# Attention maxima of two heads at once on the two halves of the PE array

## The edit

The stacks get 128 partitions, and a head of even number has its first four products in rows 0 to 63 and the other two, with the rows of the maximum, in rows 64 to 98. A head of odd number has its first four products in rows 64 to 127 and the rest in rows 0 to 34; its rows 35 to 63 are zeros in the query stack and anything finite in the key stack. The max matmul takes only the first four products, 64 rows, of the six; the maximum is thus that of a slightly rounded score, and cancels in the softmax. Consecutive max matmuls are of an even and an odd head. In the order of a step the two scores come first, then two maxima, the weighing, and two maxima. Each stack transfer is split in two, by even and odd heads (`term_rows` says where). The rows of ones and zeros come from a new input in DRAM, in six transfers on the sync queue during the stage before attention, in place of a fill from a tile of ones on ScalarE's queue.

```diff
@@ -806,8 +806,26 @@
 Q_TERMS = (0, 0, 1, 1, 0, 2)
 K_TERMS = (0, 1, 0, 1, 2, 0)
 TERMS = len(Q_TERMS)
-ROWS = TERMS * HD
 MROWS = 3
+
+
+
+MAIN = 4 * HD
+REST = (TERMS - 4) * HD
+MAIN_AT = [slice(0, MAIN), slice(MAIN, 2 * MAIN)]
+REST_AT = [slice(MAIN, MAIN + REST + MROWS), slice(0, REST + MROWS)]
+MROWS_AT = [slice(at.stop - MROWS, at.stop) for at in REST_AT]
+
+ALL_AT = [slice(0, REST_AT[0].stop), slice(0, P)]
+GAP = slice(REST_AT[1].stop, MAIN)
+
+
+def term_rows(t, odd):
+
+    first = MAIN_AT[odd].start + t * HD if t < 4 else REST_AT[odd].start + (t - 4) * HD
+    return slice(first, first + HD)
+
+
 HG = 4
 NG = AH // HG
 KT = SEQ // P
...
@@ -955,8 +971,10 @@
         if n >= 2:
             sp_.wait_ge(*scored)
     for kind, dst, base, part in (("q", S.qs, 0, Q_TERMS[t]), ("k", S.ks, HG * HD, K_TERMS[t])):
-        rows = S.qk_dram[slot, base:base + HG * HD, part, :].rearrange("(h r) c -> r h c", h=HG)
-        nc.sync.dma_start(dst[t * HD:(t + 1) * HD, slot, :, :], rows).then_inc(*S.stacked[slot].up(n, t, kind))
+        rows = S.qk_dram[slot, base:base + HG * HD, part, :].rearrange("(h two r) c -> two r h c", two=2, r=HD)
+        for odd in range(2):
+            nc.sync.dma_start(dst[term_rows(t, odd), slot, odd::2, :],
+                              rows[odd]).then_inc(*S.stacked[slot].up(n, t, kind, odd))
 
 
 def residual_and_values(nc, sems, ctx, K, io, mixed, srcT, S, V, src_mv, src_rstd, x1_dram, x1_saved):
...
@@ -1028,6 +1045,14 @@
                         sp_.wait_ge(*x1.at(b - 3))
                     nc.sync.dma_start(x[:, b % 3, :, :],
                                       xv[:, b * CPB:(b + 1) * CPB, :]).then_inc(*x_load[b % 3].up(b))
+                if (what, b) == ("load", 2):
+                    gap = io["gap_rows"]
+                    for slot in range(2):
+                        for kind, tile, at, odd, rows in (("ones", S.ks, MROWS_AT[0], 0, gap[0:MROWS, :]),
+                                                          ("both", S.ks, slice(MROWS_AT[1].start, MAIN), 1, gap),
+                                                          ("gap", S.qs, GAP, 1, gap[MROWS:, :])):
+                            nc.sync.dma_start(tile[at, slot, odd::2, :].bitcast(F32),
+                                              over_mid(rows, HG // 2)).then_inc(*S.filled.up(slot, kind))
                 if what == "residual":
                     c = slice(b * CPB, (b + 1) * CPB)
                     sp_.wait_ge(*x1.at(b))
...
@@ -1155,6 +1176,15 @@
 UNITS = [(n, q) for n in range(len(GROUPS)) for q in range(SB)]
 NU = len(UNITS)
 LEAD = KT + 4
+
+
+def max_at(k, i):
+
+
+    p, rest = divmod(k, 2 * CPB)
+    return 2 * p + i % 2, rest // 2, 2 * (rest % 2) + i // 2
+
+
 SPLIT_STEPS = 25
 
 
...
@@ -1185,11 +1215,12 @@
         scoring, weighing, ahead = 0 <= t < total, 0 < t <= total, 0 <= t + LEAD < total
         u, k = divmod(t, KT)
         mu, mk = divmod(t + LEAD, KT)
-        for half in range(2):
-            if scoring:
-                yield "score", u, k, half
-            if ahead:
-                yield "max", mu, mk, half
+        if scoring:
+            yield "score", u, k, 0
+            yield "score", u, k, 1
+        if ahead:
+            yield "max", mu, mk, 0
+            yield "max", mu, mk, 1
         if weighing:
             yield "weigh", *divmod(t - 1, KT), 0
         if ahead:
...
@@ -1267,7 +1298,7 @@
                     n, q = UNITS[u]
                     sp_.wait_ge(*rows_stored.at(u))
                     for h in range(HG):
-                        nc.sync.dma_start(qs[ROWS:ROWS + MROWS, n % 2, h, q * BLK:(q + 1) * BLK],
+                        nc.sync.dma_start(qs[MROWS_AT[h % 2], n % 2, h, q * BLK:(q + 1) * BLK],
                                           mrow[h * MROWS:(h + 1) * MROWS, u % 2, :]).then_inc(*max_row[u % 2].up(u, h))
                 if what == "save":
                     split_on_sync(nc, sp_, S, u, j)
...
@@ -1284,24 +1315,25 @@
                     if k == 0 and i == 0:
                         pe.wait_ge(*max_row[u % 2].at(u, HG - 1))
                         if u == 0:
-                            pe.wait_ge(*S.ones_in.at(0))
+                            pe.wait_ge(*S.filled.all())
                     if (u, k) != (0, 0):
                         pe.wait_ge(*exped.at(*back(u, k, 1), i))
-                    for two in range(2):
-                        h = i * 2 + two
-                        m = nc.tensor.matmul(ebank[i][:, two, :], ks[:, n % 2, h, k * P:(k + 1) * P],
-                                             qs[:, n % 2, h, q * BLK:(q + 1) * BLK], start=True, stop=True)
+                    for odd in range(2):
+                        h, rows = i * 2 + odd, ALL_AT[odd]
+                        m = nc.tensor.matmul(ebank[i][:, odd, :], ks[rows, n % 2, h, k * P:(k + 1) * P],
+                                             qs[rows, n % 2, h, q * BLK:(q + 1) * BLK], start=True, stop=True)
                     m.then_inc(*scored.up(u, k, i))
                 if what == "max":
                     n, q = UNITS[u]
-                    h, c = k // CPB, k % CPB
+                    h, c, keys = max_at(k, i)
                     at = q * BLK + c * P
                     if q == 0 and k == 0 and i == 0:
-                        pe.wait_ge(*S.stacked[n % 2].at(n, TERMS - 1, "k"))
+                        pe.wait_ge(*S.stacked[n % 2].at(n, TERMS - 1, "k", 1))
                     if step in before:
                         pe.wait_ge(*bank_read(before[step]))
-                    nc.tensor.matmul(bank[step][:, :], qs[0:ROWS, n % 2, h, at:at + P],
-                                     ks[0:ROWS, n % 2, h, i * BLK:(i + 1) * BLK], start=True,
+                    rows = MAIN_AT[h % 2]
+                    nc.tensor.matmul(bank[step][:, :], qs[rows, n % 2, h, at:at + P],
+                                     ks[rows, n % 2, h, keys * BLK:(keys + 1) * BLK], start=True,
                                      stop=True).then_inc(*summed.up(u, k, i))
                 if what == "turn_rows":
                     turned = bank[step][0:HG * MROWS, 0:BLK // 2].bitcast(BF16)
...
@@ -1367,11 +1399,11 @@
             for step in order:
                 what, u, k, i = step
                 if what == "max":
-                    h, c = k // CPB, k % CPB
+                    h, c, keys = max_at(k, i)
                     ve.wait_ge(*summed.at(u, k, i))
                     if u and k == 0 and i == 0:
                         ve.wait_ge(*negated.at(u - 1))
-                    nc.vector.tensor_reduce(mx[:, c * HG + h, i:i + 1], bank[step][:, :], AX_X,
+                    nc.vector.tensor_reduce(mx[:, c * HG + h, keys:keys + 1], bank[step][:, :], AX_X,
                                             ALU.max).then_inc(*maxed.up(u, k, i))
                 if what == "negate":
                     ve.wait_ge(*maxed.at(u, KT - 1, CPB - 1))
```

More of the change, by code:

```diff
@@ L829, in __init__ @@
         self.srcT = srcT
-        self.qs = sb("q_stack", [ROWS + MROWS, 2, HG, SEQ], BF16)
-        self.ks = sb("k_stack", [ROWS + MROWS, 2, HG, SEQ], BF16)
+        self.qs = sb("q_stack", [P, 2, HG, SEQ], BF16)
+        self.ks = sb("k_stack", [P, 2, HG, SEQ], BF16)
         self.w_qk = sb("w_qk", [P, KD, NG, 3 * HG * HD])
@@ L836, in __init__ @@
         self.parts = sb("qk_parts", [P, 2, 3, BLK], BF16)
-        self.ones = sb("ones_row", [MROWS, P], BF16)
         self.qk_dram = nc.dram_tensor("qk_rows", (2, P, 3, SEQ), BF16, kind="Internal").ap()
@@ L842, in __init__ @@
         self.loaded = sems.dma("w_qk_load", range(2))
-        self.one = sems.events("ones_row_ready", [0])
-        self.ones_in = sems.dma("ones_fill", [0])
+        self.filled = sems.dma("rows_fill", [(slot, what) for slot in range(2) for what in ("ones", "both", "gap")])
         self.projected = sems.events("qk_projected", blocks)
@@ L857, in __init__ @@
                       for s in range(SB)]
-        self.stacked = [sems.dma(f"stack{slot}", [(n, t, kind) for n in range(slot, len(GROUPS), 2)
-                                                         for t in range(TERMS) for kind in "qk"]) for slot in range(2)]
+        self.stacked = [sems.dma(f"stack{slot}", [(n, t, kind, odd) for n in range(slot, len(GROUPS), 2)
+                                                         for t in range(TERMS) for kind in "qk" for odd in range(2)]) for slot in range(2)]
     def blocks(self, j):
@@ L941, in split_on_sync @@
         if n >= 2:
-            sp_.wait_ge(*S.stacked[n % 2].at(n - 2, TERMS - 1, "k"))
+            sp_.wait_ge(*S.stacked[n % 2].at(n - 2, TERMS - 1, "k", 1))
         k = slice(w - q.start, 2 * w - q.start)
@@ L980, in residual_and_values @@
     xv = io["x"].rearrange("b (c p) d -> p (b c) d", p=P)
-    flat = S.ks[ROWS:, :, :, :].rearrange("p a h c -> p (a h c)")
     turns = [(b, k) for b in range(NBLK) for k in range(KD)]
@@ L1043, in _ @@
             nc.scalar.dma_start(S.w_sc, io["w_sc"]).then_inc(*S.loaded.up(1))
```

(7 more changed lines are left out.)

## What the kernel has to compute

```python
def attention(src, q_w, k_w, v_w, scale_w):
    b, s, d = src.shape
    h, hd = scale_w.shape                     # 16, 16
    q = (src @ q_w).reshape(b, s, h, hd).transpose(0, 2, 1, 3)
    k = (src @ k_w).reshape(b, s, h, hd).transpose(0, 2, 1, 3)
    v = (src @ v_w).reshape(b, s, h, hd).transpose(0, 2, 1, 3)
    scores = jnp.einsum('bhqd,bhkd->bhqk', q, k) / np.float32(np.sqrt(hd))
    scale = jax.nn.sigmoid(jnp.einsum('bhsd,hd->bhs', q, scale_w)) * 2.0
    scores = scores * scale[..., None]
    aw = jax.nn.softmax(scores, axis=-1)
    return jnp.einsum('bhqk,bhkd->bhqd', aw, v).transpose(0, 2, 1, 3).reshape(b, s, d)
```

## The kernel as it stood

| what | value |
|---|---|
| time, median of 3 runs | 2812.72 us (2809.52 to 2813.34) |
| the profiled execution: its time | 2814.57 us |
| the profiled execution: its span | 2812.8 us, mean granted clock 0.952 |
| busy in the span | PE 2602.7 us, DVE 2139.1, ACT 1747.9, POOL 858.2 |
| max matmuls (L1303) | 2048, from 837.9 to 2371.8 us, 377 ns or more for one |
| max reductions (L1374) | 2048, 683 ns mean, 1281.3 us busy |
| last reading of an output of attention (L1392) | 2418.5 us |
| matmuls of the scale product (L886, 64 rows, fp32) | 56, 589 ns or more for one |
| projections (L878, fp32) | 112, 590 ns or more for one |

### Profiler output for the unedited kernel

The page is one execution under the profiler, slowest core; times in us unless marked ns, Lnnn a source line. Parts: engine busy times, 40 slices in busy tenths (PEclk is TensorE's granted clock), DMA queues, the critical chain, the costliest instruction groups (busy, mean ns, idle before and its releaser), DMA issues. The chain is left out here.

```text
span 2812.8 us, 40778 instructions
## 1 busy us (share of the span) xinstructions
PE 2602.7 (93%) x14248; PEld 1140.0 (41%) x14248; DVE 2139.1 (76%) x4358; ACT 1747.9 (62%) x2263; POOL 858.2 (31%) x991
## 2 busy tenths in 40 slices
PE   6799999999449999999999999999999999886995
PEld 6466666666322333332333233333323232364553
DVE  4677777786718888888888888888888886393775
ACT  2677877775122666667666776776676767522663
POOL 1477777777511101110110110011000000144554
PEclk9999999999766999999999999999999999986998
DMA  2222232221450040404003022040040000124884
GB/s 89 88 91 76 88 95 79 84 83 57 130 75 12 10 48 12 57 13 57 12 12 46 12 35 23 12 57 1 13 57 1 1 1 1 60 68 173 283 285 145
DMA packets 108926, 178.94 MB, mean 64 GB/s; under 512 B 17251, under 2 KB 84219, under 8 KB 103459
## 3 DMA queue, kind: packets, MB, share of 16 engines
q1 hardware_dynamic: 100000, 158.10, 23.0%
q0 software_dynamic: 6016, 15.41, 1.5%
q10 hardware_dynamic: 2707, 2.84, 0.4%
HBM read 149.37 MB, written 31.21 MB: 64 GB/s over the span
## 5 line engine op out<-in xcount | busy, mean ns | idle before, releaser
L1374 DVE TENSOR_REDUCE max_part<-round_psum 128x1 f32<-128x512 f32 x2048 | 1281.3, 683 | 246.6 <-PE round_psum L1303 243.4
L1346 ACT ACTIVATE p_exp<-score_psum 128x1024 f32<-128x1024 f32 x1024 | 992.9, 1022 | 362.4 <-PE score_psum L1292 362.3
L1303 PE MATMUL round_psum<-k_stack,q_stack 96*128 96x512 bf16 x2048 | 715.0, 390 | 43.2 <-DMA k_stack<-qk_rows 39.4
L1292 PE MATMUL score_psum<-q_stack,k_stack 99*128 99x512 bf16 x2048 | 611.8, 380 | 1.7 <-ACT p_exp L1346 0.5
L1323 PE MATMUL pv_psum<-p_exp,values 128*17 128x512 f32 x4096 | 540.4, 599 | 0.0
L1303 PEld LDWEIGHTS round_psum<-k_stack,q_stack 96*128 96x128 bf16 x2048 | 158.5, 97 | 623.2 <-DVE max_part L1374 386.3
L1292 PEld LDWEIGHTS score_psum<-q_stack,k_stack 99*128 99x128 bf16 x2048 | 195.1, 98 | 260.1 <-issue 24.8
L559 PE MATMUL rot<-tokens_t,w_in 128*128 128x512 f32 x576 | 272.9, 602 | 17.2 <-DVE bc_conv L697 14.2
L1407 POOL CAST max_parts<-max_neg 128x16 bf16<-128x16 f32 x96 | 20.2, 211 | 704.6 <-DVE max_neg L1380 673.2
L1323 PEld LDWEIGHTS pv_psum<-p_exp,values 128*17 128x17 f32 x4096 | 68.0, 95 | 217.9 <-issue 215.3
L766 POOL TENSOR_TENSOR decay<-cum_rows_in,scan_cum 128x1024 f32<-128x1024 f32 x64 | 121.4, 1896 | 109.5 <-PE y_psum L588 57.9
(11 more groups left out here) (248 smaller groups left out, 3393.7 us busy)
## 6 DMA issues: line engine op xcount, KB each, us to landing
expert_w<-in_expert_w SPq DMA_DIRECT2D x39, 1028.0 KB
cum_rows_in<-cum_rows SPq DMA_DIRECT2D x64, 512.0 KB, 3.8
cum_pairs_in<-cum_rows SPq DMA_DIRECT2D x120, 128.0 KB, 3.7
qk_rows<-qk_parts SPq DMA_DIRECT2D x64, 192.0 KB, 3.1
q_stack<-qk_rows SPq DMA_DIRECT2D x48, 256.0 KB, 14.6
k_stack<-qk_rows SPq DMA_DIRECT2D x48, 256.0 KB, 16.4
token_rows<-tokens SPq DMA_DIRECT2D x16, 512.0 KB, 3.3
x_in<-in_x SPq DMA_DIRECT2D x8, 512.0 KB, 8.7
```

Of the source, the lines that this page charges most:

```text
L1292: m = nc.tensor.matmul(ebank[i][:, two, :], ks[:, n % 2, h, k * P:(k + 1) * P], qs[:, n % 2, h, q * BLK:(q + 1) * BLK], start=True, stop=True)
L1303: nc.tensor.matmul(bank[step][:, :], qs[0:ROWS, n % 2, h, at:at + P], ks[0:ROWS, n % 2, h, i * BLK:(i + 1) * BLK], start=True, stop=True). ...
L1346: nc.scalar.activation(pt[:, (k * 2 + i) % 4, :, :], ebank[i][:, :, :], ACT.Exp).then_inc(*exped.up(u, k, i))
L1374: nc.vector.tensor_reduce(mx[:, c * HG + h, i:i + 1], bank[step][:, :], AX_X, ALU.max).then_inc(*maxed.up(u, k, i))
```

## On the chip

Run time went down by 2.4%.

The changed kernel takes 2744.55 us (median of 4 runs, 2739.36 to 2746.16) against 2811.88 us for the kernel before beside it. The ratio is 0.9758, 95% interval 0.9741 to 0.9775: 67 us faster, where 148 us were forecast, and just inside the top of the forecast range. The profiled execution is the shortest of the four (2739.36 us, span 2737.6 us), so the differences of the two traces come to 75 us.

A forecast was written before the change was run, and what follows sets the result against it. TensorE was taken to bound attention, with VectorE just as full: 512 x (2.82 - 2.52) = 154 us saved, about 6 us less for the first 20 steps, net about 148 us, so 2665 us, range 2620 to 2745.

The forecast's parts named there:

- TensorE bounds attention, and the two max matmuls of a pair overlap: Attention: TensorE is busy for all of a 200 us window; each pair of max matmuls would cost one slot.
- The prediction's case without overlap: Attention: if the array halves do not overlap, the step stays near 2.82 us and the time near 2810 us.
- TensorE needs 2.82 - 0.44 = 2.38 us a step: Attention step: if each of two max pairs costs one slot, 0.44 us comes off TensorE's 2.82 us.
- VectorE at 2.40 us a step is just as full, so the two engines will disturb each other: 2.52 us: Attention step: VectorE's floor for four maxima is 2.40 us; with three result banks, 2.52 us a step was taken.
- The first 20 steps, maxima alone, give nothing: Start of attention: these steps are bound by VectorE and save nothing, about 6 us less gain.
- Twice as many stack transfers of half the size may cost a few us before the first maximum: Stack transfers ahead of attention: split in two, they may add a few us before the first maximum.
- The fill of ones is off the path: Filling the stacks' rows of ones: claimed to be off the path, with no time counted for it.
- The clock might sag to 0.78 as TensorE waits for VectorE: Attention: strongest way to slower, 3.05 us a step, adding 118 us, 2930 us; chance of slower 0.05.

## Afterwards

### Why the prediction was right in direction and wrong in size

The kernel got faster because an ordinary step of attention takes 2.604 us and not 2.824: the overlap of the two pairs of max matmuls gains 0.42 us, and two more changes of shape on TensorE cost 0.20 us of it.

- *TensorE bounds attention, and the two max matmuls of a pair overlap.* Right. With the pairs put on the same half of the array the kernel took 2924.1 us and the step 3.029 us instead of 2.604: 0.21 us for each pair, the full stream of one matmul. The prediction's case without overlap, 2.82 us a step and 2810 us, was priced too low for the same reason as the next step.
- *TensorE needs 2.82 - 0.44 = 2.38 us a step.* This is the step that failed, and the main cause of the gap between 148 us forecast and 67 us measured. It took the cost of the remaining matmuls as unchanged. But the max matmuls now use 64 rows of the array, the scores use 99 or 128, and each passage from one to the other costs 0.10 us: the weights of the next matmul are loaded only 0.31 to 0.32 us after the start of the matmul ahead, and not within 0.01 us of it, so that the next one starts after 0.31 to 0.32 us and not after 0.22. The old step had such changes only into and out of the weighing; the new one has two more. The price stood in the trace of the kernel before, 0.31 us from a max matmul to the weighing, and the sum left it out. So the step is 2.82 - 0.44 + 2 x 0.10 = 2.60 us, as measured (2.604). Shown directly: the kernel before with nothing changed but 64 rows in the max matmuls, and so four more changes a step, took 3020.9 us instead of 2813.7, 0.102 us for each change. And the changed kernel with the pairs on one half, with two more changes than the kernel before and no overlap, had a step of 3.029 us and not 2.824, again 0.102 us for each. In the 492 steps that have both scores and maxima two changes are 100 us. The Trainium skill, TensorEngine Tiling (Array Packing), section Key Properties, says that "Changing tiling mode (not just tile) drains the TensorE"; these traces agree, with 0.10 us for each change.
- *VectorE at 2.40 us a step is just as full, so the two engines will disturb each other: 2.52 us.* Wrong for the ordinary step, since TensorE's chain is longer than both figures. With reductions of half the width (half of the keys left out), VectorE waited 0.55 us ahead of each pair and the step stayed at 2.604 us. The 0.14 us a step added here (2.52 - 2.38, 69 us over 492 steps) hid most of the 100 us that the step before it left out. That 2744.6 us still lies within 2620 to 2745 is luck of this kind. The disturbance is real in the steps that carry projections, transposes or the start: the kernel with the narrower reductions was 40 us shorter, in its trace 23 us in such steps and 15 us in the 20 steps of maxima alone. A step with a projection takes 4.56 us in the changed kernel and took 4.54 before; it gave back nothing, and took 4.41 with the narrower reductions.
- *The first 20 steps, maxima alone, give nothing.* Right: 62.3 us from the first maximum to the first weighing, 61.6 before.
- *Twice as many stack transfers of half the size may cost a few us before the first maximum.* Wrong sign: TensorE's wait for the first stacks fell from 39.4 to 30.8 us (35.5 us with the fill moved behind them, and 35.2 and 35.6 us in the two other traces with the stacks so split).
- *The fill of ones is off the path.* Wrong. The six fill transfers on the sync queue made the issue of the store behind them take 10.9 us, and the load of x behind that came late; GpSimd waited 18.3 us for it, and the first stack transfer went out 17 us later. With the fill issued after the stacks the kernel took 2726.1 us, 18.5 us less.
- *The clock might sag to 0.78 as TensorE waits for VectorE.* It did not: from 1400 to 1600 us the granted clock is 1.00 (2.4 GHz) and TensorE busy for 198.35 of 200 us.

The sum by what was measured, from the traces: ordinary steps save 0.22 us each, 0.22 x 511 = 112 us; 27 us of that are not there (the excess above the median step grew from 72.0 to 98.9 us), 23 us of them in steps with other work, which save less, and 4 us in the last steps, which have no maxima and save nothing; the later first maximum takes 8 us, and the steps of maxima alone nearly 1 us. About 76 us are left. The medians of the runs differ by 67 us, since the profiled execution after was 5 us below its median and the one before 3 us above its own. Of the 81 us between forecast and measurement, 41 are thus in the ordinary step (2.604 and not 2.52 us, over 492 steps), 23 in the steps with other work, 9 ahead of the first weighing, and 8 lie between the profiled executions and the medians.

### What to carry to other kernels

Count a packed matmul by the whole chain of shapes around it: overlap gains one stream, 0.21 us for 512 bf16 columns, but every passage between full height and half height costs 0.10 us, so look for neighbours of the same shape, or an order that puts all of one shape together; no run here tests such an order. Using fewer rows without overlap can cost time: 64 rows in place of 96 alone made this kernel 207 us slower. A fill whose result is needed late still belongs behind the loads that are needed early on the same queue: that move gave 18.5 us here.

### What the runs showed that was not expected

- A matmul that starts right after one of another tile shape starts 0.31 to 0.32 us after it, and 0.22 us after one of the same shape (medians, 512 bf16 columns, clock 1.00). This holds from 99 or 128 rows to 64 and back, and the old kernel has the same 0.31 us from a max matmul on 96 rows to the weighing, whose matmuls use 17 weight columns each and start four together, within 0.02 us.
- Back to back, a 128x512 reduction from PSUM follows its forerunner at 0.60 us although one alone takes 0.68, so the two durations overlap by 0.08 us; at the pace of TensorE's new pairs every second distance is near 0.69 us, and they no longer overlap. VectorE's busy time then rises (1281.3 to 1312.4 us) with the same work, so its busy share overstates how full it is.
- The same 3 MB of first stacks took 25.5 to 25.8 us as 24 transfers in three traces and 21.1 us in a fourth, and 29.7 and 29.9 us as 12 transfers in two, from the first issue to the first maximum. While they moved, the DMA carried 131 to 133, 162, and 113 to 115 GB/s. The 24 also go to other rows of the stacks than the 12; which of the two matters, and why one trace was quicker, was not tested.
